# Normalising the first batch by quarters, low halves on VectorE, and score chunks between the transposes

### Which function is being tuned?

```python
def _L0_attn_ref(x):
    scores = jnp.einsum('bid,bjd->bij', x, x)
    attn = jax.nn.softmax(scores, axis=1)
    context = jnp.einsum('bij,bjd->bid', attn, x)
    return context
...
x = L0_attn_x
x = x + _layernorm(_L0_attn_ref(_layernorm(x, axis=-1)), axis=-1)
x = x + _layernorm(_L0_ffn_ref(_layernorm(x, axis=-1), ...), axis=-1)
return x
```

### What does the change do?

The 16 tiles of batch 0 are taken in four quarters, one for each load: statistics of quarter q+1 are issued before the normalisation of quarter q, and GpSimd's pow runs on four columns at a time. Each tile is normalised once, to float32; the float16 high half is a copy of that, by VectorE for even tiles and by ScalarE for odd ones. The low halves of batch 0 are all made by VectorE, two tiles behind. ScalarE copies the transposed tiles four tiles behind. TensorE computes chunks 0, 1 and 2 of score row 0 behind the transposes of tiles 7, 11 and 15, and chunk 3 in its old place. The order of all later rows and batches stays.

```diff
--- before.py
+++ after.py
@@ -89,6 +89,7 @@
     chunks = S // 512
     per_chunk = WPB // chunks
     loads = 4
+    per_load = WPB // loads
     ring = 4
     with ExitStack() as ctx:
         def sb(name, shape, dt=F32):
@@ -136,6 +137,7 @@
 
         stn, mvn, varn_ready, rstdn_ready, vrn_ready, xn_ready, xn_hi, xn_lo = (sem(n) for n in (
             "stn", "mvn", "varn_ready", "rstdn_ready", "vrn_ready", "xn_ready", "xn_hi", "xn_lo"))
+        x32_first, hi_first, hi_first_act = (sem(n) for n in ("x32_first", "hi_first", "hi_first_act"))
         trans_done, xnT_ready = sem("trans_done"), sem("xnT_ready")
         scores_done, raw_kept, e_full, e_hi, e_hi_act, e_lo = (sem(n) for n in ("scores_done", "raw_kept", "e_full", "e_hi", "e_hi_act", "e_lo"))
         sum_scaled, inv_ready = sem("sum_scaled"), sem("inv_ready")
@@ -199,13 +201,13 @@
 
             def low_part(n, rows):
 
-                pool.wait_ge(xn_hi, n + 1)
+                pool.wait_ge(xn_hi, n - WPB + 1)
                 nc.gpsimd.tensor_tensor(halves(n)[:, 1, :], rows, halves(n)[:, 0, :], ALU.subtract).then_inc(xn_lo, 1)
 
-            pool.wait_ge(var_first_ready, 1)
-            nc.gpsimd.tensor_tensor(rstd_first[:], var_first[:], mhalf[:], ALU.pow).then_inc(rstd_first_ready, 1)
-            for n in range(WPB):
-                low_part(n, x_first_rows[:, n, :])
+            for q in range(loads):
+                part = slice(q * per_load, (q + 1) * per_load)
+                pool.wait_ge(var_first_ready, q + 1)
+                nc.gpsimd.tensor_tensor(rstd_first[:, part], var_first[:, part], mhalf[:, 0:per_load], ALU.pow).then_inc(rstd_first_ready, 1)
             for b in range(B):
                 after = (b + 1) * WPB
                 if b < B - 1:
@@ -248,7 +250,7 @@
             def normalise(n, rows, mean, rstd):
 
                 nc.vector.tensor_scalar(halves(n)[:, 0, :], rows, mean, rstd, ALU.subtract, ALU.mult).then_inc(xn_ready, 1)
-                dve.wait_ge(xn_ready, n + 1)
+                dve.wait_ge(xn_ready, n - WPB + 1)
                 nc.vector.tensor_scalar(rows, rows, mean, rstd, ALU.subtract, ALU.mult).then_inc(xn_hi, 1)
 
             def next_norm(n):
@@ -262,18 +264,41 @@
                                                    ALU.mult, ALU.mult).then_inc(negn_ready, 1)
 
 
-            for n in range(WPB):
-                dve.wait_ge(x_first[n * loads // WPB], 16)
-                nc.vector.bn_stats(st_first[:, n, :], x_first_rows[:, n, :]).then_inc(st_first_done, 1)
-            for n in range(WPB):
-                dve.wait_ge(st_first_done, n + 1)
-                nc.vector.bn_aggr(mv_first[:, n, :], st_first[:, n, :]).then_inc(mv_first_done, 1)
-            dve.wait_ge(mv_first_done, WPB)
-            nc.vector.tensor_scalar(var_first[:], mv_first[:, :, 1], EPS, None, ALU.add).then_inc(var_first_ready, 1)
-            dve.wait_ge(rstd_first_ready, 1)
+            def first_stats(q):
+                part = slice(q * per_load, (q + 1) * per_load)
+                dve.wait_ge(x_first[q], 16)
+                for n in range(q * per_load, (q + 1) * per_load):
+                    nc.vector.bn_stats(st_first[:, n, :], x_first_rows[:, n, :]).then_inc(st_first_done, 1)
+                for n in range(q * per_load, (q + 1) * per_load):
+                    dve.wait_ge(st_first_done, n + 1)
+                    nc.vector.bn_aggr(mv_first[:, n, :], st_first[:, n, :]).then_inc(mv_first_done, 1)
+                dve.wait_ge(mv_first_done, (q + 1) * per_load)
+                nc.vector.tensor_scalar(var_first[:, part], mv_first[:, part, 1], EPS, None, ALU.add).then_inc(var_first_ready, 1)
+
+            def first_low(n):
+                dve.wait_ge(x32_first, n + 1)
+                if n % 2 == 0:
+                    dve.wait_ge(hi_first, n // 2 + 1)
+                else:
+                    dve.wait_ge(hi_first_act, n // 2 + 1)
+                nc.vector.tensor_tensor(halves(n)[:, 1, :], x_first_rows[:, n, :], halves(n)[:, 0, :], ALU.subtract).then_inc(xn_lo, 1)
+
+            first_stats(0)
+            for q in range(loads):
+                if q < loads - 1:
+                    first_stats(q + 1)
+                dve.wait_ge(rstd_first_ready, q + 1)
+                for n in range(q * per_load, (q + 1) * per_load):
+                    rows = x_first_rows[:, n, :]
+                    nc.vector.tensor_scalar(rows, rows, mv_first[:, n, 0:1], rstd_first[:, n:n + 1], ALU.subtract, ALU.mult).then_inc(x32_first, 1)
+                    if n % 2 == 0:
+                        dve.wait_ge(x32_first, n + 1)
+                        nc.vector.tensor_copy(halves(n)[:, 0, :], rows).then_inc(hi_first, 1)
+                    if n > 1:
+                        first_low(n - 2)
+            first_low(WPB - 2)
+            first_low(WPB - 1)
             nc.vector.tensor_tensor(vr_first[:], mv_first[:, :, 1], rstd_first[:], ALU.mult).then_inc(vr_first_ready, 1)
-            for n in range(WPB):
-                normalise(n, x_first_rows[:, n, :], mv_first[:, n, 0:1], rstd_first[:, n:n + 1])
             dve.wait_ge(vr_first_ready, 1)
             nc.vector.scalar_tensor_tensor(negn[:, 0, :], vr_first[:], -float(D), rstd_first[:], ALU.mult, ALU.mult).then_inc(negn_ready, WPB)
 
@@ -349,6 +374,12 @@
                                      scale=inv_sum[:, g % 2:g % 2 + 1]).then_inc(e_hi_act, 1)
 
             for n in range(WPB):
+                if n % 2 == 1:
+                    act.wait_ge(x32_first, n + 1)
+                    nc.scalar.copy(halves(n)[:, 0, :], x_first_rows[:, n, :]).then_inc(hi_first_act, 1)
+                if n > 3:
+                    keep_transposed(n - 4)
+            for n in range(WPB - 4, WPB):
                 keep_transposed(n)
             for b in range(B):
                 act.wait_ge(negn_ready, (b + 1) * WPB)
@@ -382,27 +413,31 @@
                             last = nc.tensor.transpose(ps_tr[n % 2][:, part, k, :], halves(n)[:, part, k * P:(k + 1) * P], ident[:])
                     last.then_inc(trans_done, 1)
 
+            def scores(b, j, n):
+                start = max(j, n * per_chunk) * P
+                stop = (n + 1) * 512
+                rows = slice(j * P, (j + 1) * P)
+                pe.wait_ge(xnT_ready, b * WPB + (n + 1) * per_chunk)
+                if j == 0:
+                    wait(pe, ctx_free, b * WPB + n - 3)
+                for k in range(KD):
+                    for a, c in ((0, 0), (0, 1), (1, 0)):
+                        last = nc.tensor.matmul(ps[:, 4 * (j % 2) + n, start - n * 512:512], xnT[:, a, k, rows], xnT[:, c, k, start:stop],
+                                                start=(k == 0 and a == 0 and c == 0), stop=(k == KD - 1 and a == 1))
+                return last
+
             pe.wait_ge(consts, 1)
             for n in range(WPB):
                 transposes(n)
+                if n % per_chunk == per_chunk - 1 and n > per_chunk:
+                    scores(0, 0, n // per_chunk - 1)
 
             for b in range(B):
                 for j in range(WPB):
                     g = b * WPB + j
-                    rows = slice(j * P, (j + 1) * P)
                     wait(pe, e_full, g - 1)
-
-
-                    for n in range(j // per_chunk, chunks):
-                        start = max(j, n * per_chunk) * P
-                        stop = (n + 1) * 512
-                        pe.wait_ge(xnT_ready, b * WPB + (n + 1) * per_chunk)
-                        if j == 0:
-                            wait(pe, ctx_free, b * WPB + n - 3)
-                        for k in range(KD):
-                            for a, c in ((0, 0), (0, 1), (1, 0)):
-                                last = nc.tensor.matmul(ps[:, 4 * (j % 2) + n, start - n * 512:512], xnT[:, a, k, rows], xnT[:, c, k, start:stop],
-                                                        start=(k == 0 and a == 0 and c == 0), stop=(k == KD - 1 and a == 1))
+                    for n in range(chunks - 1 if g == 0 else j // per_chunk, chunks):
+                        last = scores(b, j, n)
 
                     for i in range(j):
                         if i == j - 1:
```

### What did one profiled run look like?

How to read it: one execution, slowest core, us unless ns; L and a number is a source line. 1 busy time by engine, 2 the same in 40 slices (tenths; PEclk the granted TensorE clock), 3 DMA queues, 4 the chain that set the end, 5 groups by cost and what they waited for, 6 DMA issues and landing times.

```text
span 3130.2 us, 79769 instructions
## 1 busy us (share of the span) xinstructions
PE 2972.5 (95%) x24952; PEld 2580.2 (82%) x24952; DVE 2653.0 (85%) x7690; ACT 1876.1 (60%) x4314; POOL 1753.6 (56%) x2083
## 2 busy tenths in 40 slices
PE   7999999954999999999999999999999999999997
PEld 3868676853888888888888888888888888888886
DVE  6989888656888888888888888899999999999995
ACT  5343435212667666666766676676667666666763
POOL 2323232125666666666666666676677667767663
PEclk9999999966999999999999999999999999999999
DMA  1111111151111111111111111122221211122121
GB/s 39 55 55 55 55 55 48 51 204 50 49 50 48 50 54 50 49 54 47 49 50 53 50 49 55 49 57 57 63 59 55 60 56 56 56 62 61 54 60 43
DMA packets 273326, 177.65 MB, mean 57 GB/s; under 512 B 95758, under 2 KB 271090, under 8 KB 272754
## 3 DMA queue, kind: packets, MB, share of 16 engines
q1 hardware_dynamic: 273138, 175.50, 19.2%
HBM read 104.08 MB, written 54.54 MB: 51 GB/s over the span
## 4 chain that ended last, share of the span: by engine, by line
PE 74%; POOL 1%; issue 1%; DVE 0%; ACT 0%; DMA 0%; POOLq 0%; SPq 0%; DVEq 0%; ACTq 0%
PE b_ps L834 17%; PE b_ps L909 15%; PE b_ps L920 10%; PE b_ps L862 8%; PE b_ps L850 7%; PE b_ps L888 6%; PE b_ps L875 6%; PE b_ps L819 2%; PE b_ps L812 2%; PE b_ps L801 1%; POOL b_sq L1155 0%; POOL b_rn L1188 0%; POOL b_t L1177 0%; POOL b_kr L1193 0%; DVE b_probs L1103 0%
## 5 line engine op out<-in xcount | busy, mean ns | idle before, releaser
L967 ACT ACTIVATE b_probs<-b_probs,b_negmax 128x256 f32<-128x256 f32 x1024 | 505.9, 496 | 78.3 <-DVE b_negmax L1103 77.4
L834 PE MATMUL b_ps<-b_wqkv,b_hT_hi 128*128 128x512 f32 x1536 | 494.6, 403 | 1.0 <-DVE b_hT_lo L991 1.0
L909 PE MATMUL b_ps<-b_h2T,b_w 128*128 128x256 f16 x4224 | 474.1, 273 | 6.4 <-DMA b_h2T<-b_xh_hl 6.4
L909 PEld LDWEIGHTS b_ps<-b_h2T,b_w 128*128 128x128 f16 x4224 | 414.3, 98 | 55.2 <-DMA b_h2T<-b_xh_hl 6.8
L1155 POOL TENSOR_TENSOR b_sq<-b_sq 128x512 f32<-128x512 f32 (+5 forms) x768 | 418.9, 545 | 64.8 <-ACT b_sq L948 24.7
L1188 POOL TENSOR_TENSOR b_rn<-b_ss_min,b_mhalf 128x16 f32<-128x16 f32 x128 | 377.4, 2949 | 109.9 <-DVE b_ss_min L1015 109.7
L1116 DVE TENSOR_SCALAR b_probs<-b_probs,b_rinv 128x256 f32<-128x256 f32 x1024 | 409.6, 442 | 18.2
L1165 POOL TENSOR_TENSOR b_rstd<-b_var,b_mhalf 128x1 f32<-128x1 f32 x128 | 72.1, 564 | 552.0 <-DVE b_var L1076 552.0
L417 PE MATMUL a_ps<-a_xn_hl,a_E 128*128 128x256 f16 x3072 | 344.5, 273 | 8.8 <-DVE a_E L293 8.8
L920 PE MATMUL b_ps<-b_w,b_hid 128*128 128x256 f32 x1536 | 342.2, 379 | 1.2 <-DVE b_hid L1139 1.2
L417 PEld LDWEIGHTS a_ps<-a_xn_hl,a_E 128*128 128x128 f16 x3072 | 299.4, 98 | 44.2 <-ACT a_e L366 9.6
(11 more groups left out here) (138 smaller groups left out, 6221.7 us busy)
## 6 DMA issues: line engine op xcount, KB each, us to landing
b_hx<-xs_dram SPq DMA_DIRECT2D x256, 64.0 KB, 1.9
b_rot<-rot_dram SPq DMA_DIRECT2D x128, 128.0 KB, 2.1
b_xr<-xs_dram SPq DMA_DIRECT2D x128, 128.0 KB, 2.1
xp_dram<-b_xp SPq DMA_DIRECT2D x128, 128.0 KB, 1.7
b_h<-xp_dram SPq DMA_DIRECT2D x256, 64.0 KB, 1.8
a_x_res<-in_L_attn_x_dram SPq DMA_DIRECT2D x64, 128.0 KB, 2.2
x_dram<-a_x SPq DMA_DIRECT2D x64, 128.0 KB, 1.7
xs_dram<-a_xo SPq DMA_DIRECT2D x64, 128.0 KB, 1.8
```

The costliest lines, as they stand in the source:

```text
L834: last = nc.tensor.matmul(ps[:, bank, :], hT[:, k, :], wqkv[:, ds(layer(s), 1), part, k, bank * INNER:(bank + 1) * INNER], start=(k == 0 a ...
L909: last = nc.tensor.matmul(ps[:, bank, half * 2 * P:(half + 1) * 2 * P], w1[:, ds(layer(2 * j), 1), wp, k, first:first + P], h2T[:, hp, k, ...
L967: nc.scalar.activation(probs[:, h, :], probs[:, h, :], ACT.Exp, bias=negmax[:, h:h + 1], scale=-1.0, accum_out=rowsum[:, h:h + 1]).then_in ...
```

### How long did it take before?

| | before |
|---|---|
| time, median of 3 runs | 3130.56 us (3128.81 to 3132.86) |
| time of the profiled execution | 3132.01 us |
| its span | 3130.2 us |
| mean granted clock of TensorE | 0.979 |
| PE busy | 2972.5 us (95%) |
| DVE busy | 2653.0 us (85%) |
| ACT busy | 1876.1 us (60%) |
| POOL busy | 1753.6 us (56%) |

### What did the forecast say?

VectorE was taken to set the pace of batch 0's opening. An earlier last low half (4.4 us) and a shorter tail (0.5 us) summed to 4.9 us gained, giving 3125.7 us, range 3121.5 to 3130.

### Did it help?

The kernel needs nearly the same time, 0.25% less.

| | before | after |
|---|---|---|
| median of 9 runs each, in the same comparison | 3129.49 us (3128.81 to 3132.86) | 3121.90 us (3120.79 to 3124.34) |
| ratio | | 0.9975, 95% interval 0.9965 to 0.9985 |
| span of the profiled execution (its own time) | 3130.2 us (3132.01) | 3120.9 us (3122.74) |
| first statistics on VectorE | 5.38 us | 5.21 us |
| last low half of batch 0 ends | 32.37 us | 26.70 us |

A forecast was written before the change was run, and what follows sets the result against it.

The forecast's parts named there:

- Within 0.2%: Whole kernel's time: a change of no more than 0.2% either way, chance 0.68, against 0.30 for faster and 0.02 for slower.
- From there each row follows the one before it, so what the opening saves should reach the end.: Score rows after row 0: the opening's whole saving, forecast at 4.9 us, carries through to the kernel's end.
- First term: VectorE's opening of batch 0: statistics 7.8 us, sixteen tiles 14.7 us, last low half near 28 against 32.4, 4.4 us gained.
- The small pows hide behind the next quarter's statistics: Opening of batch 0: GpSimd's pows by quarters are covered by VectorE's statistics, where one 16-column pow took 2.91 us.
- Second term: Behind the last low half: twelve of 24 score matmuls leave, up to 3.4 us, mostly given back; 0.5 us gained.
- gives back most of it: TensorE falls two to four tiles behind VectorE, catches up after the last low half; of up to 3.4 us, 0.5 remains.
- VectorE takes over GpSimd's work, so the gain is less than the wait and the idle suggest: Batch 0's low halves on VectorE: about 0.92 us a tile, limiting the gain at the last low half to 4.4 us.
- The way to be slower: Opening: slow interleaved chunks, ScalarE's queued odd high halves and VectorE's waits end it 4 us later, 3134.5 us; slower 0.02.

### Why was the prediction right in direction and short in size?

It was forecast that the opening loses 4.9 us and the kernel takes 3125.7 us, in a range of 3121.5 to 3130. Measured: 3121.9 us, ratio 0.9975 (0.9965 to 0.9985), an opening shorter by 8.0 us. The time lies 0.4 us inside the low edge of the range. "Within 0.2%" was called likeliest, at 0.68; the median moved by 0.25%, and the interval reaches to both sides of 0.2%.

Each tile of batch 0 is normalised and split into a float16 high half and low half, and row 0 of the scores needs all sixteen tiles. The last low half ends the normalisation; the tail is the time from there to ScalarE's copy of row 0.

**The main cause.** ScalarE got score row 0 8.0 us earlier because two waits ahead of it were filled, and the kernel became 7.6 us faster. (1) Of the score matmuls of row 0, which took 6.9 us behind the last transposes, half were moved between the transposes: this alone, in the kernel before, brought row 0 forward by 4.28 us and the median down by 4.1 us. (2) The wait of 3.1 us for one pow of sixteen columns was hidden by taking statistics and pow by quarters: put back in the changed kernel, it set row 0 back by 3.85 us (3.1 of wait, and 0.6 more of waits on ScalarE). The third part, sharing a tile's work anew, gave nothing with the moved matmuls alone (35.60 against 35.47 us for row 0) and 1.4 us once the quarters were there. Counted from the first statistics the steps add up: 34.37 us before, 30.23 with the moved matmuls, 30.35 with the new tiles, 26.54 with the quarters.

This split is shown for the opening. For the whole time it is shown for the moved matmuls alone: added to the kernel before they gave 4.1 us, taken from the changed kernel they cost 2.2, in step with their openings (4.3 and 2.3). The quarters don't measure alike. With one pow put back the kernel took 3132.8 us, 10.9 more than the changed one, of which the opening explains 3.85; with the quarters added to the moved matmuls and the old tiles, row 0 came 2.3 us earlier and the time hardly moved (3124.5 us against 3124.6).

**"From there each row follows the one before it, so what the opening saves should reach the end."** It did for this change. All 15 rows of batch 0 that ScalarE copies came 8.00 us earlier, and those of batch 1 8.01. Besides, the lead changes in steps of 1.7 us, from TensorE's clock (below). It was no general truth: in the two kernels just named the time did not follow the opening.

**First term, the last low half: 4.4 us forecast, 5.67 measured.** The mechanism was right. The end was forecast near 28 and came at 26.70: VectorE started 0.17 us earlier, the statistics took 7.2 us instead of 7.8 (1.79 a quarter), the tiles 14.3 instead of 14.7, of which 0.9 were waits on ScalarE's odd high halves. "The small pows hide behind the next quarter's statistics" held: 1.02 to 1.26 us for four columns, and no wait.

**Second term, the tail: 0.5 us forecast, 2.33 measured. This is the step that failed.** It was said that twelve matmuls leave the tail for up to 3.4 us and that TensorE's backlog "gives back most of it". The trace of the changed kernel puts both sizes elsewhere. From the first score matmul behind the last transposes to ScalarE's copy it is 2.85 us instead of 6.92: 4.07 us saved. Half the matmuls left, and with them the slow ones: before, the first seven spacings were 0.43 us and the rest 0.21 to 0.22, and the mean over all 24 hid that. The slow matmuls now ran in the first moved group of six, where TensorE had time. The backlog, from the last low half to the first score matmul, grew from 0.46 to 2.20 us: 1.74 given back, and not 2.9. With the moved matmuls put back behind the transposes, row 0 came 2.3 us later: the tail grew by 3.4 us, and VectorE, with nothing to wait for, was done 1.1 us earlier. So the moved matmuls gain 2.3 us net in the changed kernel by a run too, of which a part given back falls in the first term.

The Trainium skill, in "TensorE: Matmul & The Clock Gate", section "Wait — 56ns, not 53.3ns?", has matmuls of 512 columns start 426.7 ns apart at 1.2 GHz and 215.7 ns at 2.4 GHz. The 0.43 us and the 0.21 to 0.22 us of these traces agree.

**What was said to limit VectorE.** "VectorE takes over GpSimd's work, so the gain is less than the wait and the idle suggest" was right in that the move doesn't help: with the low halves back on GpSimd row 0 was taken at 31.17 us against 31.75, and the median was 3121.3 us against 3121.9, no difference that can be measured.

**The way to be slower** (the moved matmuls run slowly, odd high halves queue on ScalarE, VectorE waits, the opening ends 4 us later) did occur as a mechanism: the first six moved matmuls started 0.43 us apart, and VectorE waited 0.9 us. It was outweighed.

### What carries over to other kernels?

At a stage seam, ask first what the next stage can begin with the parts that are ready: here moving two groups of six matmuls between the transposes was worth 4.3 us of the opening's 8.0, more than all changes to the normalisation behind it. A reduction whose last step waits on another engine is best cut so that the next part's work covers that wait; four small pows of 1.02 to 1.26 us instead of one of 2.91 us caused no wait here. Price the matmuls that leave a tail by their own spacing in the trace, not by the mean, and look at a long loop behind the change before taking an opening's gain as the kernel's.

### What did the runs show of the hardware?

**A clock drop at the seam of two batches costs 1.7 us, and it comes at one seam and not at another that runs the same instructions.** Between two batches, and between the rows and the context products of one batch, TensorE is idle for parts of some microseconds. The windows of the kernel before at the seam to batch 1, then of the kernel after at the seam to batch 2 (columns: stretch and length, busy time of PE, PEld, DVE, ACT and POOL, granted clock, DMA share, GB/s):

```profile
188.00:190.00 2.00, 1.29 (x8) 0.69 (x9) 1.48 (x4) 0.59 (x1) 1.03 (x2) 0.85 0.15 52
190.00:192.00 2.00, 2.00 (x6) 0.70 (x5) 1.42 (x4) 0.00 (x0) 0.36 (x2) 0.50 0.68 210
192.00:194.00 2.00, 2.00 (x9) 0.81 (x8) 0.72 (x3) 0.00 (x0) 0.55 (x1) 0.79 0.00 1
```

```profile
336.00:338.00 2.00, 0.99 (x7) 0.59 (x8) 1.78 (x6) 0.55 (x1) 0.98 (x3) 0.88 0.01 3
338.00:340.00 2.00, 2.00 (x7) 0.63 (x5) 1.15 (x3) 0.03 (x1) 0.67 (x2) 0.50 0.74 224
340.00:342.00 2.00, 2.00 (x9) 0.86 (x8) 0.99 (x4) 0.00 (x0) 0.55 (x1) 0.77 0.10 35
```

In each the granted clock falls to 0.50, the level of 1.2 GHz, behind the idle time, and ScalarE waits 6.34 us for the first row. At the same seam of the other kernel (184 to 186 us after, 346 to 348 us before) it reads 1.00, and ScalarE waits 4.65 us: a difference of 1.69 us. ScalarE's copy at the seam to batch 1, first in the kernel before and then in the kernel after:

```profile
196.06 1.76 ACT L361 COPY a_E<-a_ps 128x1920 f32<-128x1920 f32 x1 [6.34 <-PE a_ps L404]
```

```profile
188.05 1.76 ACT L392 COPY a_E<-a_ps 128x1920 f32<-128x1920 f32 x1 [4.65 <-PE a_ps L425]
```

Over the seven traces there are 21 such seams, three a kernel. In ten of them ScalarE waits 6.33 or 6.34 us, in eleven 4.65, and never anything between; which seams are slow differs from kernel to kernel. What decides it, these runs don't show. The lead of the changed kernel goes along. It is 8.00 us through the rows of batch 0, 6.33 in its context products (its clock had read 0.50 from 92 to 94 us, that of the kernel before 1.00 at 100 to 102), 8.01 again in batch 1 and 6.32 in batch 2. Through the first tiles of phase B, where granted clocks between 0.5 and 1.0 alternate in both, it grew to 10.25 us, and the whole profiled span ended 9.3 us shorter, where the medians differ by 7.6: the profiled execution of the kernel before was 2.5 us above its median, that of the kernel after 0.8. So a lead read at one place is good to a few us at the end, and the spread of the times, 3.6 us for the kernel after, is of that size.

**The granted clock can read full while matmuls run at half rate.** The first seven spacings of the score matmuls in the kernel before are 0.43 us, though the granted clock of that stretch reads 1.00; from 36 to 40 us, at 0.21 to 0.22 us, it reads the same. In the opening the spacing of the matmuls is the better witness. The window from 33 to 36 us, columns as above, has nine matmuls in 3 us:

```profile
33.00:36.00 3.00, 3.00 (x9) 0.98 (x7) 0.00 (x0) 0.59 (x1) 0.00 (x0) 1.00 0.02 5
```

**VectorE beside GpSimd.** With the low halves on GpSimd, VectorE's float16 copy took 0.64 us while GpSimd subtracted and 0.29 us otherwise; the normalisation took up to 0.76 instead of 0.41. The Trainium skill, "SBUF — State Buffer", section "Who interferes with whom", says that copies, casts and `tensor_scalar` in a two-port mode and GpSimd take turns on one port pair for a whole instruction. The copies agree with that. It cost nothing in that kernel, because another engine set the pace. In the kernel before VectorE set it, at 1.0 us a tile, and there the float32 normalisation took 0.64 us instead of 0.41 beside GpSimd.

**A far loop can take the gain back.** With one pow for all sixteen tiles the opening was 4.15 us shorter than before and the kernel 4.1 us slower (ratio 1.0016, 1.0007 to 1.0025): in its profiled execution TensorE waited twelve times in the loop of the second layer for the transposed loads of the feed-forward matmuls, 5.3 us together, where the kernel before and the kernel after have no such wait, and four tiles of that loop mostly took 73.5 to 73.9 us instead of 73.1 to 73.4. Nothing in that loop's program had been changed. What set it off was not tried.
